# Experts split two steps later, constants loaded from another queue

**Trace summary.** The page is one execution under the profiler, slowest core; times in us unless marked ns, Lnnn a source line. Parts: engine busy times, 40 slices in busy tenths (PEclk is TensorE's granted clock), DMA queues, the critical chain, the costliest instruction groups (busy, mean ns, idle before and its releaser), DMA issues.

```text
span 980.7 us, 12470 instructions
## 1 busy us (share of the span) xinstructions
PE 776.5 (79%) x3922; PEld 367.5 (37%) x3922; DVE 802.7 (82%) x1706; ACT 801.8 (82%) x845; POOL 614.6 (63%) x651
## 2 busy tenths in 40 slices
PE   1331446789989998999899899989998989976652
PEld 1110112344434443444344344434443444435552
DVE  3355888999999999999999999999999942238995
ACT  6364699989989998999899989989998811119997
POOL 6445999978778887888788877878887320000000
PEclk8665667899999999999999999999999999997676
DMA  7366798778768676977777787878775300879896
GB/s 210 101 157 207 179 225 204 192 195 195 194 174 216 177 205 160 243 172 191 205 200 186 205 190 195 200 181 215 184 189 111 87 1 0 311 295 347 301 366 234
DMA packets 262677, 191.18 MB, mean 195 GB/s; under 512 B 210002, under 2 KB 210258, under 8 KB 261074
## 3 DMA queue, kind: packets, MB, share of 16 engines
q1 hardware_dynamic: 262610, 190.38, 70.7%
HBM read 91.52 MB, written 48.50 MB: 143 GB/s over the span
## 4 chain that ended last, share of the span: by engine, by line
ACT 43%; DVE 30%; issue 11%; PE 7%; POOL 7%; DMA 2%; SPq 0%; ACTq 0%; DVEq 0%; POOLq 0%
DVE ps_t L767 12%; DVE wgt L735 10%; ACT wgt L495 9%; ACT wgt L501 8%; ACT ps_t L510 6%; PE ps_z L915 4%; ACT adj_in L495 3%; ACT ps_t L512 3%; DVE x_in L754 3%; ACT adjT L600 2%; PE ps_o L931 2%; PE ps_t L931 2%; POOL adj_in L412 1%; ACT o_stage L544 1%; ACT zT L530 1%
## 5 line engine op out<-in xcount | busy, mean ns | idle before, releaser
L915 PE MATMUL ps_z<-adjT,x1p 128*128 128x512 f16 x1536 | 344.2, 381 | 0.0
L900 PE MATMUL ps_h<-w0T,x_turn 128*128 128x512 f16 x768 | 208.8, 430 | 133.1 <-DVE x_in L754 121.9
L767 DVE TENSOR_TENSOR ps_t<-ps_t,wgt 128x1024 f32<-128x1024 f32 x192 | 236.2, 1230 | 17.0 <-ACT ps_t L506 9.7
L735 DVE SCALAR_TENSOR_TENSOR wgt<-wgt,ps_t 128x1024 f32<-128x1024 f32 x192 | 225.0, 1216 | 23.3 <-ACT ps_t L512 23.3
L915 PEld LDWEIGHTS ps_z<-adjT,x1p 128*128 128x128 f16 x1536 | 150.3, 98 | 181.6 <-issue 4.8
L495 ACT ACTIVATE wgt<-adj_in,neg_mu 128x1024 f32<-128x1024 f32 x192 | 205.6, 1134 | 6.2 <-issue 4.3
L501 ACT ACTIVATE wgt<-wgt 128x3072 f32<-128x3072 f32 x64 | 176.2, 2754 | 0.0
L900 PEld LDWEIGHTS ps_h<-w0T,x_turn 128*128 128x128 f16 x768 | 78.9, 107 | 253.0 <-issue 180.4
L931 PE MATMUL ps_o<-zT,w_sel 128*128 128x512 f16 x684 | 156.9, 379 | 1.1 <-DMA w_sel<-w_planes 1.1
L417 POOL TENSOR_TENSOR adj_cut<-adj_in,adj_cut 128x1024 f16<-128x1024 f32 x64 | 136.5, 2133 | 5.4
L476 POOL TENSOR_TENSOR r_nmr<-r_mv,r_std 128x4 f32<-128x4 f32 x16 | 3.2, 199 | 166.6 <-ACT r_std L593 166.6
(11 more groups left out here) (162 smaller groups left out, 873.2 us busy)
## 6 DMA issues: line engine op xcount, KB each, us to landing
adj_in<-in_adj_dram SPq DMA_DIRECT2D x64, 512.0 KB, 3.9
x_in<-in_x_dram SPq DMA_DIRECT2D x64, 256.0 KB, 4.3
x_spill<-x_in SPq DMA_DIRECT2D x28, 512.0 KB, 3.3
out_spill<-o_stage SPq DMA_DIRECT2D x49, 256.0 KB, 3.0
w_sel<-w_planes SPq DMA_DIRECT2D x8, 1024.0 KB, 5.4
adjT<-x_spill SPq DMA_DIRECT2D x6, 1024.0 KB, 9.2
out_dram<-adjT SPq DMA_DIRECT2D x6, 1024.0 KB, 11.5
adjT<-in_L_gnn_expert_w_dram SPq DMA_DIRECT2D x4, 1024.0 KB, 6.3
```

The source lines that it names most:

```text
L735: v.scalar_tensor_tensor(out=wgt[:, m % 2, j, :], in0=wgt[:, m % 2, j, :], scalar=SUM_SCALE / W0_SCALE, in1=tot, op0=ALU.mult, op1=ALU.mul ...
L767: v.tensor_tensor(tot, tot, wgt[:, n % 2, j, :], ALU.add).then_inc(dve_tot, 1)
L900: last = te.matmul(ps_h[:, n % 2, :], xT[:, n % 2, left, c, :], w0T[:, right, c, :], start=(c + i == 0), stop=(c == C - 1 and i == 2))
L915: last = te.matmul(ps_z[:, u % 2, :], x1p[:, b % 2, left, t, k * P:(k + 1) * P], adjT[:, b % 2, right, t, half * HALF:(half + 1) * HALF], ...
```

**Old kernel.**

- Median of 3 runs: 981.57 us (979.28 to 981.74)
- Profiled execution: 982.44 us, its span 980.7 us
- Busy over the span: PE 776.5, DVE 802.7, ACT 801.8, POOL 614.6 us
- DVE busy, in tenths, first eight of 40 slices: 3 3 5 5 8 8 8 9
- DMA engines' busy share, in tenths, the same slices: 7 3 6 6 7 9 8 7
- One load of an expert (L329, 1024 KB): 6.3 us from issue to landing, median of 4
- Chain that ended last: ACT 43%, DVE 30%, issue 11%, PE 7%, POOL 7%, DMA 2%

**Computes.**

```python
def layer0(x, r, mu, prec, W):                # r = adj, (8, 1024, 1024); W (4, 128, 512)
    diff = (r[..., None] - mu) ** 2
    w = exp(-0.5 * diff / (1e-14 + prec ** 2))
    w = w / sum(w, axis=-1)                   # over the 4 Gaussians
    ws = sum(w, axis=2)                       # row sums, (8, 1024, 4)
    return reshape(einsum('bknd,nod->bkno', ws[..., None] * x[:, :, None, :], W))

def layer1(x, adj, router_w, router_b, expert_w, gamma, beta):   # expert_w (4, 512, 512)
    top1 = argmax(mean(x, axis=1) @ router_w + router_b)         # one expert for each graph
    out = adj @ (x @ expert_w[top1])
    # batch norm over all nodes of the graphs that share an expert, then relu
    return relu(bn(out) * gamma[top1] + beta[top1])

x = layernorm(x + layer0(x, adj, ...))
x = layernorm(x + layer1(x, adj, ...))
```

**Change tried.** SyncE still issues the load of expert e in its step e, but POOL takes its high half in step e+2, DVE its low half in step e+3 and SyncE stores both in step e+4. The two tables of constants are issued by ACT ahead of its load of a function table, in the other order, and no longer by SyncE. No computation is added or removed.

```diff
--- before.py
+++ after.py
@@ -33,6 +33,9 @@
 ADJ_RING = 3
 X_RING = 10
 RING = 6
+
+
+EXPERT_LAG = 2
 
 
 Z_LAG = 10
@@ -246,8 +249,6 @@
 
         @block.sync
         def _(sp):
-            sp.dma_start(neg_mu[:], mean_rel.rearrange("(o k) -> o k", o=1).broadcast_to([P, NK])).then_inc(gauss_landed, 16)
-            sp.dma_start(two_var[:], prec_rel.rearrange("(o k) -> o k", o=1).broadcast_to([P, NK])).then_inc(gauss_landed, 16)
             adj_tiles = adj.rearrange("b (t p) n -> (b t) p n", p=P)
             x_tiles = x.rearrange("b (t p) n -> (b t) p n", p=P)
             x1_pairs = x1_spill.rearrange("b (g t p) n -> (b g) p t n", t=2, p=P)
@@ -328,9 +329,10 @@
                 if n < E:
                     sp.dma_start(expert_in[:, n, :].rearrange("p (c k) -> p c k", c=C),
                                  expert_w.rearrange("e (c p) k -> e p c k", p=P)[n]).then_inc(experts_landed[n], 16)
-                if 2 <= n < 2 + E:
-                    sp.wait_ge(dve_wlo, n - 1)
-                    sp.dma_start(w_planes[n - 2].rearrange("p a c k -> p a (c k)"), planes(n - 2)).then_inc(planes_stored, 16)
+                e = n - EXPERT_LAG - 2
+                if 0 <= e < E:
+                    sp.wait_ge(dve_wlo, e + 1)
+                    sp.dma_start(w_planes[e].rearrange("p a c k -> p a (c k)"), planes(e)).then_inc(planes_stored, 16)
                 if n == 7:
                     with nc.allow_non_contiguous_dma("two small transposed tables"):
                         for k in range(C):
@@ -460,9 +462,10 @@
                     cut_adj(n + 1)
                 if n + 2 < TILES:
                     cut_x(n + 2)
-                if n < E:
-                    pool.wait_ge(experts_landed[n], 16)
-                    g.tensor_scalar(planes(n)[:, 0, :], expert_in[:, n, :], W_SCALE, 1.0, ALU.mult,
+                e = n - EXPERT_LAG
+                if 0 <= e < E:
+                    pool.wait_ge(experts_landed[e], 16)
+                    g.tensor_scalar(planes(e)[:, 0, :], expert_in[:, e, :], W_SCALE, 1.0, ALU.mult,
                                     ALU.mult).then_inc(pool_whi, 1)
                 if n % 2 == 1 and 0 <= n - 3 < TILES:
                     norm_pair((n - 3) // 2)
@@ -481,6 +484,8 @@
         @block.scalar
         def _(act):
             s = nc.scalar
+            act.dma_start(two_var[:], prec_rel.rearrange("(o k) -> o k", o=1).broadcast_to([P, NK])).then_inc(gauss_landed, 16)
+            act.dma_start(neg_mu[:], mean_rel.rearrange("(o k) -> o k", o=1).broadcast_to([P, NK])).then_inc(gauss_landed, 16)
             s.preload_act_table_set("natural_log_exp_and_others")
             act.wait_ge(dve_alpha, 2)
             s.activation(root_sq[:], two_var[:], ACT.Ln).then_inc(act_root, 1)
@@ -775,8 +780,8 @@
                     y_mean_var(n - 2)
                 if 0 <= n - O_LAG - 1 < TILES:
                     o_stats(n - O_LAG - 1)
-                if 1 <= n <= E:
-                    e = n - 1
+                e = n - EXPERT_LAG - 1
+                if 0 <= e < E:
                     dve.wait_ge(pool_whi, e + 1)
                     v.scalar_tensor_tensor(out=planes(e)[:, 1, :], in0=expert_in[:, e, :], scalar=W_SCALE,
                                            in1=planes(e)[:, 0, :], op0=ALU.mult, op1=ALU.subtract).then_inc(dve_wlo, 1)
```

**Estimate beforehand.** The prediction took the first steps to be bound by a chain through the expert loads (SyncE, POOL, DVE, row sums). Sum: 981.6 - 36.2 (waits, net of low halves) + 2 (POOL, DMA) - 0.5 (constants), about 947 us, range 941 to 955 us.

**Effect.** Run time went down by 2.5%.

The changed kernel takes 956.43 us (955.22 to 957.29, 4 runs) against 981.65 us: faster, at 0.9749 of the time before (95% interval 0.9729 to 0.9768), or 25.2 us less. The prediction had been 947 us, its range 941 to 955 us. The spans of the two profiled executions are 980.7 and 955.5 us.

What follows compares the result with a forecast made beforehand.

Steps and rivals of the forecast that it cites:

- the waits lie on the path: First steps: DVE's 36.0 us idle before low halves holds up ACT and TensorE; with experts landed, these waits should go.
- the long stage behind the first steps gives no gain back: After the first steps: ACT and DVE are busy 192.06 and 189.15 us of 200 us, so the gain stays.
- the row sums of the early tiles move up: First steps: row sums of tile 7 start at 107.8 us against 144.02 us, a saving of 36.2 us.
- The strongest case for slower: Later stage: TensorE's clock near 0.86 instead of 0.98, 13 us more per 200 us, about 985 us; chance of slower 0.02.
- constants from ACT's queue land 0.5 us sooner: Kernel start: DVE waits for constants until 5.76 us; issued first from ACT's queue they land about 0.5 us sooner.
- the low halves give back 4 us: First steps: four low halves of 2.29 us enter steps with 1.30 us DVE idle, giving back about 4 us.
- 2 us off for POOL's high halves in shorter steps and for crowded DMA queues: First steps: expert loads, stores and high halves squeeze into steps of 11 us instead of 18 us; 2 us lost, estimated.
- the start: Row sums of tile 0 start when its reciprocal is ready, at 26.1 us, with constants about 0.5 us sooner.
- the first step: From tile 0's to tile 1's row sums: some 11.5 us, because the product of x and W ends a little late.

**Why the prediction was right in its direction and too high in its gain.**

**What made the kernel faster.** Before, each expert's load came late behind a transpose that waited for TensorE. POOL waited for the load, 37.7 us over four experts, DVE waited for POOL, 36.0 us, and the row sums stood behind DVE. With the experts split two steps after their load, POOL doesn't wait for them and DVE's waits are 5.0 us. The later split alone, with the constants left where they were, took 951.66 us against 981.55 us: these 29.9 us are the main cause of the gain. The move of the constants to ACT's queue, by itself, made the kernel before slower, 987.4 us.

**Right: the waits lie on the path, and the long stage behind the first steps gives no gain back.** The forecast that the row sums of the early tiles move up and the later stage keeps its pace held. From tile 13 to 63 the row sums are 25.6 us earlier, and from 200 to 400 us ACT is busy for 192.39 us at a granted clock of 0.98, against 192.06 us at 0.98 before. The strongest case for slower, a lower TensorE clock in that stage after the earlier start, did not come; a lower clock in one step ahead of it, at 141 to 149 us, did cost a little, as told below.

**Wrong in sign: constants from ACT's queue land 0.5 us sooner.** They were used at 7.70 us instead of 5.76 us. The move took away their place ahead of everything else: the first tiles' loads now go at the same time on the other queue. At the head of SyncE's queue the two tables had taken 2.9 and 4.5 us from issue to landing; in the changed kernel they took 4.9 and 6.5 us, and with SyncE's loads held until they had landed 2.5 and 3.3 us. The Trainium skill, DMA: Bandwidth & Descriptors, section Queues, rings and completion order, says that each DMA engine takes turns between the queues it has work for, a packet at a time, and that ACT and SyncE share the same 16 engines; the trace agrees with a second queue that is no private path.

The delay then grew from 1.94 us to 4 us by the first square, which ACT starts at 14.88 us instead of 10.91 us. DVE's few small operations on the constants fell into the time of POOL's long ones, as some had before. Timeline of the kernel before, and of the kernel after:

```profile
7.24 1.04 DVE L640 TENSOR_TENSOR root<-root,root_sq 128x4 f32<-128x4 f32 x1
...
8.40 1.03 DVE L644 TENSOR_SCALAR root_sq<-root 128x4 f32<-128x4 f32 x1
...
10.91 3.23 ACT L495 ACTIVATE wgt<-adj_in,neg_mu 128x1024 f32<-128x1024 f32 x3 [4.30 <-issue]
```

```profile
9.06 2.12 POOL L419 TENSOR_TENSOR adj_cut<-adj_in,adj_cut 128x1024 f16<-128x1024 f32 x1
9.21 1.99 DVE L643 TENSOR_SCALAR root_sq<-root_sq 128x4 f32<-128x4 f32 x1
...
11.82 0.16 DVE L649 TENSOR_SCALAR root_sq<-root 128x4 f32<-128x4 f32 x1
...
14.88 3.23 ACT L500 ACTIVATE wgt<-adj_in,neg_mu 128x1024 f32<-128x1024 f32 x3 [6.33 <-issue]
```

Before, the DVE operation that now takes 1.99 us took 0.17 us, but two others took 1.04 and 1.03 us, so DVE's whole chain on the constants grew only from 3.67 us (5.76 to 9.43 us) to 4.28 us (7.70 to 11.98 us), by 0.6 us. The other 1.4 us lie between its end and ACT's first square, where ACT only loads four registers from the result: 1.48 us before, 2.90 us after. The profile names no releaser there, and why this stretch grew stays open. Against the forecast the row sums of tile 0 start 30.06 - 25.6 = 4.5 us late.

**About right: the low halves give back 4 us.** The forecast charged DVE's own 2.29 us, less 1.30 us of idle time, for each expert. Counted by the tile whose row sums DVE makes, the experts fall into steps 2 to 5. These took 12.92, 11.91, 15.71 and 11.90 us, together 52.4 us instead of 4 x 11.04 = 44.2 us, so 8.3 us were given back. In steps 2 and 4 DVE waited 1.07 and 3.86 us for POOL's high half, 4.9 us that belong to the next term. Without these waits all four steps last 11.9 us, and 3.4 us are given back.

**Wrong in size: 2 us off for POOL's high halves in shorter steps and for crowded DMA queues.** This is the step of the forecast that failed by most: it was an estimate with no sum behind it, and in its place DVE waited 4.9 us for POOL, and 2.5 us more went in steps 10 to 12. First the 4.9 us. POOL's timeline after:

```profile
52.69 2.63 POOL L414 TENSOR_SCALAR adj_in<-adj_in 128x1024 f32<-128x1024 f32 x1 [0.60 <-DMA adj_in<-in_adj_dram]
...
61.26 1.91 POOL L468 TENSOR_SCALAR x1p<-adjT 128x2048 f16<-128x2048 f32 x1
...
64.27 2.53 POOL L447 TENSOR_SCALAR x1p<-x_in 128x512 f16<-128x512 f32 x1
...
77.81 1.90 POOL L468 TENSOR_SCALAR zT<-adjT 128x2048 f16<-128x2048 f32 x1
79.78 3.15 POOL L414 TENSOR_SCALAR adj_in<-adj_in 128x1024 f32<-128x1024 f32 x1
```

POOL works from 52.69 to 79.71 us without waiting for data, 27 us for two steps of DVE's 11 us pace. Each high half costs it 1.9 us, and DVE's low half makes the POOL operation beside it longer: 2.63 us and 3.15 us against a median of 1.04 us, and 2.53 us against 0.62 us. POOL was busy for 63% of the span before, and the forecast made no count of its work in a step of the new length. With POOL's high halves nearly left out (128 of 2048 columns written), DVE's wait in step 2 went, that in step 4 fell from 3.86 to 0.46 us, and the kernel took 951.33 us. The order of the loads matters less: with one tile of adj and one of x loaded a step earlier POOL began its first high half 9 us sooner but then waited 6.6 us for the next tile, and the kernel took 956.01 us; with the expert loads issued behind the tiles' loads it took 954.82 us.

Now the 2.5 us. Tiles 10 to 12 lose 28.1 - 25.6 = 2.5 us of what had been gained. In step 10 ACT waits 3.6 us for TensorE's first product of the second layer. Timeline of the kernel before, and of the kernel after:

```profile
165.65 5.34 PE L915 MATMUL ps_z<-adjT,x1p 128*128 128x512 f16 x24
...
173.89 0.57 ACT L530 ACTIVATE zT<-ps_z 128x512 f16<-128x512 f32 x1
```

```profile
140.75 1.01 PE L896 MATMUL ps_s<-ones_h,x1p 128*128 128x1 f16 x32 [3.77 <-POOL x1p L449]
...
141.62 7.78 PE L920 MATMUL ps_z<-adjT,x1p 128*128 128x512 f16 x24
...
149.45 0.60 ACT L535 ACTIVATE zT<-ps_z 128x512 f16<-128x512 f32 x1 [3.56 <-PE ps_z L920]
```

Two things make it late. POOL finishes the tile that this product needs at 139.54 + 1.16 = 140.70 us, 5.2 us ahead of when ACT could take the product up; before, it was 9.8 us ahead (164.08 against 173.89 us, with no wait). And the product itself, the same 24 matmuls, takes 7.78 us instead of 5.34 us. TensorE's granted clock is 0.50 from 140 to 144 us, the lower of its two levels (1.2 GHz), and 1.00, the upper one (2.4 GHz), only from 147 us. Before, it was 1.00 during the whole product. TensorE had stood idle for 3.77 us ahead of these matmuls, waiting for POOL's tile; before, it had worked without a pause from 160.28 us. By estimate, with 5.34 us the product would have ended at 146.96 us and ACT would have waited 1.1 us, and with POOL's old lead it would not have waited at all. So 2.4 of the 3.6 us go with the lower clock; that the idle time ahead of the product is why the clock was lower, no run shows.

Why POOL was late is only argued. Ahead of this tile it had paused 2.67 us for an adj tile, until 128.01 us. SyncE issued that tile's load at 122.51 us, behind the last store of the experts and eight loads of the batch-norm tables, now in one step. No run moved the store or the tables. The wait was 2.9 to 3.9 us in every run with the later split, and the product took 7.1 to 8.2 us in each of them.

**The sum.** Forecast 34.7 us, measured 25.2 us. The forecast was too high by 9.5 us. Of these, 4.5 us are the start, and 4.9 + 2.5 - 2.0 = 5.4 us are the term for POOL and the DMA queues, measured at 7.4 us. The other way went the low halves, which gave back 0.6 us less than forecast, and the first step, which was 0.2 us shorter (11.34 us, forecast 11.5 us): 9.1 us in all. That leaves 0.4 us, which the profiled executions show behind the last row sums: these are 25.6 us earlier, and the spans are 25.2 us apart.

**What to carry to other kernels.**

When a wait on the path is removed, ask of every engine, also of one that is idle a third of the time, what it has to do in a step of the new length: an average over the whole span hides the few steps in which it becomes the limit. A small table that starts a chain belongs ahead of the bulk loads in time, not merely on a queue of its own. When a wait for TensorE is new, look at its granted clock and not only at when its work began: of 3.6 us here, 2.4 us were the same product at a lower clock. Undo the parts of a change one by one: here one part gave 29.9 us and the other, alone, cost 5.9 us.

**What the runs showed of the hardware.**

- Two loads of 2 KB on ACT's queue landed 4.9 and 6.5 us after their issue beside bulk loads on SyncE's queue, and 2.5 and 3.3 us without them; at the head of SyncE's queue, with the bulk loads behind them, they had taken 2.9 and 4.5 us. Holding back all bulk loads by 3.7 us made the kernel about 5.5 us faster, in a single execution.
- The same 24 matmuls of 512 columns took 5.34 us at a granted clock of 1.00, and 7.78 us at a mean granted clock of 0.68 after TensorE had been idle for 3.77 us.
- DVE and POOL can hold each other up until an instruction has ended: a 128x4 operation of DVE took 1.99 us instead of 0.17 us beside a 2.12 us operation of POOL, and POOL's 1.04 us operation took up to 3.15 us beside DVE's 2.29 us low half. The Trainium skill, SBUF — State Buffer, section SBUF: two separate sides, calls the port pair that these two engines share an exclusive lock, held for the full instruction; the trace agrees, since 9.21 + 1.99 = 11.20 us is the end of POOL's 9.06 + 2.12 = 11.18 us.
